# Shared-key attentions: plain scores in a ring of four single banks, value products and the result's turn one pair later

### Which function is being tuned?

```python
def _L3_xattn_ref(q, k, v):              # q: normed x; k and v: both ctx_512
    b, s, _ = q.shape
    QH, KVH = (32, 8); D = E // QH; G = QH // KVH        # D = 16, G = 4
    qh = q.reshape(b, s, KVH, G, D).transpose(0, 2, 3, 1, 4)
    kh = k.reshape(b, s, KVH, D).transpose(0, 2, 1, 3)
    vh = v.reshape(b, s, KVH, D).transpose(0, 2, 1, 3)
    scores = jnp.einsum('bkgsd,bktd->bkgst', qh, kh) * (1.0 / jnp.sqrt(D))
    attn = jax.nn.softmax(scores, axis=-1)
    out = jnp.einsum('bkgst,bktd->bkgsd', attn, vh)
    return out.transpose(0, 3, 1, 2, 4).reshape(b, s, E)
x = x + _L2_xattn_ref(_layernorm(x), ctx_512, ctx_512)
...
x = x + _L3_xattn_ref(_layernorm(x), ctx_512, ctx_512)
```

### What was edited?

The four banks of plain scores, used before as two sets of two banks with one reduction (128 x 1024) for each set, are used one by one, with one reduction (128 x 512) and one semaphore step for each pair. The value products go behind pairs 7, 11, 15 and 3 of the next group instead of 6, 10, 14 and 2, and ScalarE's move of the result goes behind exponential 3 instead of 2. With that the turn, still placed behind pair 7, comes after the first value products of its group. VectorE's division comes behind the maximum of pair 7; before it came behind set 4, that is pairs 8 and 9.

```diff
-    LAST, VALUES, MOVE, RES = 2, (6, 10, 14), 2, 7
+    LAST, VALUES, MOVE, RES = 3, (7, 11, 15), 3, 7
...
-        score, scoreT, res = [room.psum[:, 1024 * m:1024 * m + 1024] for m in range(2)], room.banks[4:4 + TURNS], room.banks[7]
+        score, scoreT, res = room.banks[0:4], room.banks[4:4 + TURNS], room.banks[7]
...
-                if n % 2 == 0:
-                    pe.wait_ge(maxed, SETS * g + m + 1)
-                mm = pe.matmul(score[m % 2][:, 512 * (n % 2):512 * (n % 2) + S], qT[r][half(par, USED), jj, t * P:(t + 1) * P],
-                               kT[r][half(par, USED), :], start=True, stop=True)
-                if n % 2 == 1:
-                    mm.then_inc(scored, 1)
+                pe.wait_ge(maxed, PAIRS * g + n + 1)
+                pe.matmul(score[n % 4][:, :], qT[r][half(par, USED), jj, t * P:(t + 1) * P], kT[r][half(par, USED), :],
+                          start=True, stop=True).then_inc(scored, 1)
...
-            dve.sem_inc(maxed, 2)
+            dve.sem_inc(maxed, 4)
...
-            def max_set(g, m):
-                jj, _, t = head_tile(2 * m)
-                dve.wait_ge(scored, SETS * g + m + 1)
-                dve.tensor_reduce(maxima[:, 2 * jj:2 * jj + 2, t], score[m % 2].rearrange("p (h s) -> p h s", h=2), AX.X, ALU.max).then_inc(maxed, 1)
+            def maximum(g, n):
+                jj, par, t = head_tile(n)
+                dve.wait_ge(scored, PAIRS * g + n + 1)
+                dve.tensor_reduce(maxima[:, 2 * jj + 1 - par, t:t + 1], score[n % 4][:, :], AX.X, ALU.max).then_inc(maxed, 1)
...
-                for m in range(SETS):
+                for n in range(PAIRS):
                     if ahead >= 2:
-                        max_set(s + 2, m)
-                    if m == (RES + 1) // 2 and not is_first(s):
+                        maximum(s + 2, n)
+                    if n == RES and not is_first(s):
                         finish(s - 1)
```

More of the change, by code:

```diff
@@ L1391, in stage_attend_shared @@
     PAIRS = H * TB
-    SETS = PAIRS // 2
     RING, SLOTS = 2 * H, 4
@@ L1537, in scores @@
                 jj, par, t = head_tile(n)
-                r, m = place % SLOTS, n // 2
+                r = place % SLOTS
                 if n == 0:
                     pe.wait_ge(landed[r], LOADS * DMA * (use(place, j) + 1))
-                if n % 2 == 0:
-                    pe.wait_ge(maxed, SETS * g + m + 1)
-                mm = pe.matmul(score[m % 2][:, 512 * (n % 2):512 * (n % 2) + S], qT[r][half(par, USED), jj, t * P:(t + 1) * P],
-                               kT[r][half(par, USED), :], start=True, stop=True)
-                if n % 2 == 1:
-                    mm.then_inc(scored, 1)
+                pe.wait_ge(maxed, PAIRS * g + n + 1)
+                pe.matmul(score[n % 4][:, :], qT[r][half(par, USED), jj, t * P:(t + 1) * P], kT[r][half(par, USED), :],
+                          start=True, stop=True).then_inc(scored, 1)
             def scores_T(g, place, j, n):
@@ L1634, in _ @@
             dve.wait_ge(consts, 4)
-            def max_set(g, m):
-                jj, _, t = head_tile(2 * m)
-                dve.wait_ge(scored, SETS * g + m + 1)
-                dve.tensor_reduce(maxima[:, 2 * jj:2 * jj + 2, t], score[m % 2].rearrange("p (h s) -> p h s", h=2), AX.X, ALU.max).then_inc(maxed, 1)
+            def maximum(g, n):
+                jj, par, t = head_tile(n)
+                dve.wait_ge(scored, PAIRS * g + n + 1)
+                dve.tensor_reduce(maxima[:, 2 * jj + 1 - par, t:t + 1], score[n % 4][:, :], AX.X, ALU.max).then_inc(maxed, 1)
             def split_maxima(g, place):
                 hi, lo = split[:, :, 0, :], split[:, :, 1, :]
-                dve.wait_ge(maxed, 2 + SETS * (g + 1))
+                dve.wait_ge(maxed, 4 + PAIRS * (g + 1))
                 if not (isinstance(g, int) and g < 1):
@@ L1661, in finish @@
                                   inv[:, :, :].rearrange("p t (h o) -> p t h o", o=1).to_broadcast([P, TB, H, HD]), ALU.mult).then_inc(finished, 1)
-            for m in range(SETS):
-                max_set(0, m)
+            for n in range(PAIRS):
+                maximum(0, n)
             split_maxima(0, 0)
-            for m in range(SETS):
-                max_set(1, m)
+            for n in range(PAIRS):
+                maximum(1, n)
             def slot(s, place, j, ahead):
```

### Where does the old version spend its time?

How to read it: one execution, slowest core, us unless ns; L and a number is a source line. 1 busy time by engine, 2 the same in 40 slices (tenths; PEclk the granted TensorE clock), 3 DMA queues, 4 the chain that set the end, 5 groups by cost and what they waited for, 6 DMA issues and landing times. The chain is left out here.

```text
span 4312.5 us, 61624 instructions
## 1 busy us (share of the span) xinstructions
PE 3586.3 (83%) x16914; PEld 2348.5 (54%) x16918; DVE 2323.3 (54%) x3739; ACT 1901.2 (44%) x3267; POOL 607.8 (14%) x901
## 2 busy tenths in 40 slices
PE   3369997999737996588888699998987888888998
PEld 2147775666525885233333377887762333325886
DVE  6954454555342334655555445665566555545665
ACT  5643323555213543344444433665334444444343
POOL 2410003544211001200000130221110000000000
PEclk7679998999858998567676699999996767658999
DMA  4434441300013333411110253676433111101223
GB/s 139 144 107 138 138 133 67 130 0 0 23 60 122 105 112 108 149 36 33 32 35 24 77 191 106 233 245 211 137 102 116 32 35 32 32 19 56 95 94 113
DMA packets 191369, 405.49 MB, mean 94 GB/s; under 512 B 45892, under 2 KB 46020, under 8 KB 190578
## 3 DMA queue, kind: packets, MB, share of 16 engines
q1 hardware_dynamic: 157906, 287.52, 21.2%
q0 software_dynamic: 22480, 96.23, 6.6%
q10 hardware_dynamic: 10864, 20.45, 1.3%
HBM read 313.37 MB, written 88.08 MB: 93 GB/s over the span
## 5 line engine op out<-in xcount | busy, mean ns | idle before, releaser
L1639 DVE TENSOR_REDUCE at_maxima<-psum 128x2 f32<-128x1024 f32 x512 | 612.1, 1220 | 500.5 <-PE psum L1543 499.4
L1621 ACT ACTIVATE at_probs<-psum 128x512 f32<-128x512 f32 x1024 | 549.3, 599 | 608.6 <-PE psum L1559 603.4
L1559 PE MATMUL psum<-at_qT,at_kT 50*128 50x512 f32 x1024 | 530.9, 621 | 167.2 <-DVE at_result L1660 120.3
L1559 PEld LDWEIGHTS psum<-at_qT,at_kT 50*128 50x128 f32 x1024 | 234.2, 262 | 675.7 <-issue 399.6
L1543 PE MATMUL psum<-at_kT,at_qT 48*128 48x512 f32 x1024 | 549.6, 635 | 18.4 <-DVE at_maxima L1639 14.7
L1572 PE MATMUL psum<-at_probs,at_vals 128*32 128x512 f32 x2048 | 414.6, 892 | 0.0
L573 PE MATMUL psum<-f_xT_hi,ffn_w_hi 128*128 x1024 | 405.8, 396 | 10.2 <-DVE ffn_w_lo L486 2.6
L573 PE MATMUL psum<-f_xT_lo,ffn_w_hi 128*128 x1024 | 405.6, 396 | 0.0
L1543 PEld LDWEIGHTS psum<-at_kT,at_qT 48*128 48x128 f32 x1024 | 231.1, 259 | 94.8 <-DVE at_maxima L1639 89.4
L590 PE MATMUL psum<-ffn_w_hi,ffn_hid_hi 128*128 128x512 f32 x768 | 269.4, 391 | 1.3 <-ACT ffn_hid_hi L636 1.3
L387 PE MATMUL psum<-ident,n_normed 128*128 128x128 f32 x448 | 93.5, 380 | 196.7 <-ACT n_normed L353 157.7
(11 more groups left out here) (396 smaller groups left out, 7279.3 us busy)
## 6 DMA issues: line engine op xcount, KB each, us to landing
ffn_w_raw<-in_stream SPq DMA_DIRECT2D x262, 256.0 KB, 2.8
ffn_w_hi<-quantized SPq DMA_DIRECT2D x66, 512.0 KB, 3.5
ffn_w_hi<-quantized SPq DMA_DIRECT2D x65, 256.0 KB
at_qT<-q_hi SPq DMA_DIRECT2D x256, 64.0 KB, 2.2
ffn2a_w_raw<-in_shared2a SPq DMA_DIRECT2D x26, 512.0 KB, 3.6
ffn2b_w_raw<-in_shared2b SPq DMA_DIRECT2D x26, 512.0 KB, 3.6
qz_raw<-in_stream SPq DMA_DIRECT2D x17, 768.0 KB, 4.2
quantized<-qz_quant POOLq DMA_DIRECT2D x16, 768.0 KB, 3.5
```

Source lines behind the costliest of these rows:

```text
L1559: pe.matmul(scoreT[turn_of(n)][:, :], kT[r][half(h % 2, USED + 2), t * P:(t + 1) * P], qT[r][half(h % 2, USED + 2), h // 2, :], start=True ...
L1621: act.activation(probs[n % RING][:, :], scoreT[turn_of(n)][:, :], ACT.Exp, scale=factor).then_inc(exped, 1)
L1639: dve.tensor_reduce(maxima[:, 2 * jj:2 * jj + 2, t], score[m % 2].rearrange("p (h s) -> p h s", h=2), AX.X, ALU.max).then_inc(maxed, 1)
```

### How fast was the old version?

| what | value |
|---|---|
| median of 3 runs | 4300.75 us |
| the profiled execution, its span | 4315.3 us, 4312.5 us |
| TensorE, VectorE, ScalarE busy in the span | 83%, 54%, 44% |
| maxima of plain scores, L1639, two banks each | 512 x 1220 ns = 612.1 us |
| exponentials, L1621 | 1024 x 599 ns, with the moves between |
| plain scores, L1543, first to last | 1774.3 us to 3850.7 us, in two attentions |
| TensorE busy in 2000 to 2100 us, granted clock | 87.06 us, 0.65 |
| granted clock, windows from 1780 to 2360 us | 0.61, 0.72, 0.65, 0.70, 0.64, 0.74 |
| granted clock, windows from 3240 to 3840 us | 0.65, 0.66, 0.68, 0.68 |

### What did the forecast say?

The prediction took TensorE, unevenly fed, to pace the two shared-key attentions. From 4301 us it took 110 for the holes, 30 between value products and 70 for the clock: about 4090 us, range 3970 to 4190.

### Did it help?

Change in run time: -10.0%.

The changed kernel took 3867.05 us (median of 4 runs, 3861.06 to 3873.9) against 4298.32 us before (4 runs). The ratio is 0.9003, 95% interval 0.8958 to 0.9048: some 431 us less.

What follows compares the result with a forecast made beforehand.

Steps and rivals of the forecast that it cites:

- about 110 us: At the turned result's bank, once per group: TensorE's 2.06 us standing shrinks to 0.1 to 0.4 us, 62 x 1.8.
- The gain between value products, "about 30 us": Four pairs between value products: single banks free scores earlier, some 0.4 us each in the third of groups at high clock.
- The clock, "70 us": In the attentions, granted clock 0.61 to 0.74: fewer holes may keep the clock up for longer, put at 70 us.
- A clock held throughout would give over 200: Upper case of the clock term in the attentions: over 200 us in place of the 70 us put in the sum.
- The dearer reductions: 1024 more VectorE instructions, 0.65 to 0.7 us per reduction, could make VectorE pace at low clock: near 4340 us; slower 0.03.

### Why was the prediction right in direction and wrong in size?

Forecast were 4090 us with a range of 3970 to 4190; the change gave 3867.05 us in place of 4298.32 us.

The main cause of the measured outcome is VectorE's order. Each of the two attentions works off 32 groups of 16 pairs of scores; once per group TensorE turns the result of the group before into a bank of scores, and VectorE divides it there. In the kernel before, this division stood behind the reduction of pairs 8 and 9, which TensorE scored only behind the turn. TensorE then stood about 2 us per group for the bank (120.3 us in 62 waits), and it did most of its work at the low clock (granted clock 0.68 in the attentions). With only the division moved ahead of that reduction the kernel took 4017.9 us (ratio 0.9347), and the clock in the attentions was 1.00 and 0.92. With only the division moved back in the finished kernel it took 4052.26 us instead of 3867.05 us, and the clock fell from 0.99 to 0.83 and 0.85. The rest came with the waits of VectorE and TensorE at the value products: with the division moved ahead and the products one pair later, and still two sets of two banks, the kernel took 3861.88 us.

Step by step:

- **That VectorE's order makes the hole, TensorE's wait of about 2 us per group, and that it shrinks to 0.1 to 0.4 us: right.** It is 0.26 us. The term "about 110 us" measured 105 us (120.3 less 15.4 us).
- **The gain between value products, "about 30 us": mis-sized, about 117 us.** The prediction saw four pairs at 3.28 us at the high clock, gave single banks 0.4 us of gain on each such stretch, and counted it in the third of the groups that ran at the high clock before. A stretch fell to 2.69 us, so 0.4 was nearly right (0.58). What failed is the third: of the 62 groups after, 55 run at a clock of 1.00 throughout. Over all 62 groups the prediction's own 0.4 us would have been 99 us. The reason was also seen only in half: each product stood between the two pairs of a set of two banks, so VectorE sat idle for 0.9 to 1.1 us at three of four products per group, and TensorE later for VectorE. Single banks remove most of this and moving the products, which the prediction did not price at all, nearly all of it: with the early division in all three and the clock at 1.00, groups took 13.90 us, with single banks 12.03 us, and with the products moved 11.48 us (in both steps some 0.5 us is the shorter wait for the division).
- **The clock, "70 us": mis-sized, about 209 us by the estimate below.** This is the step that failed: the prediction let the clock stay low in most groups with the holes gone, and it was 0.99 in the steady part of both attentions. These 139 us alone carry the sum below the range, and the count of a third in the step before is the same error again. "A clock held throughout would give over 200", which the prediction named but did not put in its sum, was the case that came.
- **Two banks or one: nothing, once the products are moved.** Without the ring, but with early division and later places, the kernel took 3861.88 us (ratio 0.8982, 0.8957 to 0.9007), which cannot be told from the whole change.
- **The dearer reductions, which the prediction feared: not there.** One takes 681 ns from start to end, within its 0.65 to 0.7 us, but they overlap: eight in a row take 4.84 us, and four of two banks take 4.84 us too. VectorE is now close to the limit, though, with 92% of the time busy in the attentions, and 90% without the ring.

How the last two sizes are worked out: no group before ran at 1.00 throughout. With the early division a group at 1.00 took 13.90 us, and around the division two products lay 4.10 us apart there; in the kernel before, in a stretch at the high clock, 5.34 us. So before, at the high clock, a group would have taken some 15.14 us, an estimate. From there to the 11.56 us after are 3.58 us, times 62 that is 222 us, of which 105 are the hole; the other 117 are put down to the waits at products. Three stretches per group that are 0.58 us shorter give 108 us of these directly. The rest of 431 us, 209 us, is put down to the clock. Neither 117 nor 209 is measured by itself.

Is the hole then what sets the clock? Only together with the other standing. With the products moved one pair later and nothing else, the hole stayed 1.95 us (120.9 us in 62 waits), yet the clock rose from 0.68 to 0.81 and 0.83 and the kernel took 4068.13 us (ratio 0.9472). With the hole put back alone in the finished kernel it was 0.83 and 0.85, with the waits at the products and a hole of 0.76 us 1.00 and 0.92, and with those waits and the full hole, as before, 0.68. With the ring of four single banks alone, seven groups in a row kept 1.00 with a hole of nearly 1.9 us in each, and then the clock fell to 0.54. The Trainium skill, TensorE: Matmul & The Clock Gate, "The HAM clock gate", puts it as "the default state is throttled, and activity releases the throttle"; the traces agree, in that every mix with less standing of TensorE than the kernel before had a higher clock than its 0.68. The same page, under "A second HAM failure mode: psum-queue depth-cycling", tells of small idle times between groups of matmuls that are enough to make the clock go up and down, and the kernel before shows that too, with no wait for the division longer than 2.1 us: one of its groups took 20.47 us at a granted clock of 0.59, the next 17.22 us at 0.79. Which hole brings the clock down, and why those seven groups escaped, stays open.

The parts are not additive. Alone against the kernel before, the early division took 285 us off, the later places 224 us and the ring 146 us (medians, against 4303.19 and 4292.01 us for the kernel before in the same two sets of runs); together they give 431 us. Each lessens the standing of the same engine, and the clock can be won only once. (Ring and later places also remove the same waits at the products.)

### What carries over to other kernels?

Where a stretch runs at a granted clock well below 1.00, price a wait of TensorE at more than its length: here 105 us of holes and some 117 us of smaller waits brought an estimated 209 us of clock with them. And when such a wait goes, count every other gain of the stretch at the clock after the change, not at the one before. Look in a consumer's fixed order for an item that waits on work issued behind the thing that it holds up, and move it first; that was one line, and alone it brought 285 us where the whole change brought 431. And when a consumer takes buffers in sets, put other work of the producer between sets, never within one: this did all that finer buffers would have done.

### What did the runs show that was not expected?

- A hole of 1.87 to 1.89 us in each of seven groups of 13.6 us left the clock at 1.00 (the ring alone), while holes of 1.8 to 2.1 us went with clocks of 0.68 to 0.85 over whole attentions. The clock is not told by the length of the hole alone.
- Once down, the clock did not come back at once: in the ring alone the window of 81 us behind the fall had 0.77, in the same loop as the 95 us at 1.00 before it.
- Twice in each attention, eight groups apart, a group is longer even in the kernel after: 15.69 us in place of 11.56 once (at a granted clock of 0.89) and 13.4 us the other three times. The program has its loop over eight groups there, so the turn of the loop is the likely reason, which was not tried. VectorE sits idle for 1.8 to 1.9 us with nothing that it waits for, and ScalarE and TensorE stand with it:

```profile
1907.53 0.17 DVE L1642 CAST at_split<-at_maxima 128x16 fp32r<-128x16 f32 x1 [1.93 <-issue]
```

In the ring alone the fall of the clock followed such a group (2.43 us idle of the same kind). Whether it was the trigger was not tried, and it can't be the only one: with the late division in the finished kernel the clock fell to 0.78 behind a group of 13.22 us like the ones before it.
